# Attention scores in four row groups of 32 rows, and one predicated copy for all sixteen heads

## What was changed

The keys' block-diagonal matrix is built per group of 32 rows, which hold two heads: each of the two halves of the model dimension has four such groups. A score matmul takes 32 rows and 160 columns, and group i writes bank i, so eight matmuls replace four. The heads then lie in the order (group, half, head of the group), and the host permutes the value and output weights to match. One predicated copy reads all four banks. Bank 3 now belongs to the scores; the ten transposes of the probabilities go through bank 4 (four), bank 5 (four) and bank 4 again (two), in three calls, the last behind the logits. Tiles 0 and 1 start their scores only when all 16 tiles of x are transposed, and VectorE masks them after the second value block; GpSimd's bias additions and ScalarE's first exponentials are placed anew.

```diff
@@ -29,7 +29,9 @@
...
 HCH = HC * KP // P
 VW = DK + 1
-S_HEADS = 512 // KP
+RG = 4
+RH = HC // RG
+PR = P // RG
 NEG_FILL = -10000.0
 PAD_FILL = -3.0e38
@@ -41,7 +43,7 @@
...
 W_MAT = KC * FI
 
-L_COL = S_HEADS * KP
+L_COL = KC * RH * KP
 V_COLS = 512 // HCH // 16 * 16
 R_COL = 320
@@ -65,7 +67,9 @@
...
             return ctx.enter_context(nc.semaphore(name))
 
-        ps = [ctx.enter_context(nc.psum_tensor(f"ps{n}", [P, 512], F32)) for n in range(8)]
+        ps_low = ctx.enter_context(nc.psum_tensor("ps_low", [P, RG, 512], F32))
+        ps = [ps_low[:, n, :] for n in range(RG)]
+        ps += [ctx.enter_context(nc.psum_tensor(f"ps{n}", [P, 512], F32)) for n in range(RG, 8)]
@@ -101,7 +105,7 @@
         pt = [old(f"pt{n}", [P, 2 * HCH, P]) for n in range(2)]
         vb = old("vb", [P, B, KC, HCH, HC, VW])
-        kbd = old("kbd", [P, B * KC * HC * KP])
+        kbd = old("kbd", [P, B, KC, RH, KP])
         mask_all = old("mask_all", [P, NT, NK], U8)
         mask_now = old("mask_now", [P, 2, NK], U8)
...
@@ -451,10 +456,8 @@
             pool.wait_ge(dve_c, DVE_KT)
             for c in range(KC):
-                k0 = (KC + c) * HC * KP
-                pool.tensor_tensor(kbd[:, k0:k0 + HC * KP].rearrange("p (h k) -> p h k", h=HC),
-                                   kt[:, c, KP:2 * KP].unsqueeze(1).to_broadcast([P, HC, KP]),
-                                   blk[:, :].unsqueeze(2).to_broadcast([P, HC, KP]), ALU.mult).then_inc(kbd_done, 1)
+                pool.tensor_tensor(kbd[:, 1, c, :, :], kt[:, c, KP:2 * KP].unsqueeze(1).to_broadcast([P, RH, KP]),
+                                   blk2[:, :].unsqueeze(2).to_broadcast([P, RH, KP]), ALU.mult).then_inc(kbd_done, 1)
@@ -515,11 +518,10 @@
...
                     pool.tensor_tensor(xnow(t), xnow(t), gbo[:, :], ALU.add).then_inc(res_done, 1)
 
-            add_bias(0, 6)
+            add_bias(0, 12)
             subtract(0, 0)
-            add_bias(6, 10)
             subtract(1, 1)
-            add_bias(10, NT)
+            add_bias(12, NT)
@@ -617,7 +619,7 @@
...
 
             def probs(t, u, n):
-                bank, lo, cols = ((3, 0, 512), (4, 4, 512), (5, 8, 256))[n]
+                bank, lo, cols = ((4, 0, 512), (5, 4, 512), (4, 8, 256))[n]
                 act.wait_ge(pt_ps, 3 * t + (n + 1))
                 if has(t, 2):
@@ -696,12 +698,12 @@
...
                     transposed(2 * m + (u - 2), u)
                     normalise(2 * m + u, u)
-            exps(0, 0)
             for t in range(NT - 2, NT):
                 transposed(t - 2, t % 2)
...
             transposed(NT - 2, 0)
             transposed(NT - 1, 1)
+            exps(0, 0)
             for t in range(2, 2 * GT):
                 attend(t, t // GT, t % GT)
@@ -848,16 +850,19 @@
...
 
 
-            def probs_t(t, u):
-                pe.wait_ge(exp_done, t + 1)
-                for n, (bank, chunks) in enumerate(((3, (0, 1, 2, 3)), (4, (4, 5, 6, 7)), (5, (8, 9)))):
-                    if n == 2 and has(t, 2):
-                        pe.wait_ge(x2_done, t - 1)
+            def probs_t(t, u, n):
+                if n == 0:
+                    pe.wait_ge(exp_done, t + 1)
                     if has(t, 1):
                         pe.wait_ge(pt_done, 3 * t)
-                    for i, j in enumerate(chunks):
-                        mm = pe.transpose(ps[bank][:, i * P:(i + 1) * P], p_sb[u][:, j * P:(j + 1) * P], ident[:, :])
-                    mm.then_inc(pt_ps, 1)
+                if n == 1 and has(t, 2):
+                    pe.wait_ge(x2_done, t - 1)
+                if n == 2:
+                    pe.wait_ge(pt_done, 3 * t + 1)
+                bank, chunks = ((4, (0, 1, 2, 3)), (5, (4, 5, 6, 7)), (4, (8, 9)))[n]
+                for i, j in enumerate(chunks):
+                    mm = pe.transpose(ps[bank][:, i * P:(i + 1) * P], p_sb[u][:, j * P:(j + 1) * P], ident[:, :])
+                mm.then_inc(pt_ps, 1)
 
             def out_t(t, u):
@@ -882,14 +887,11 @@
             def scores(t, u, b):
                 pe.wait_ge(now_done, t + 1)
-                cut = S_HEADS * KP
                 for c in range(KC):
-                    k0 = b * (KC * HC * KP) + c * HC * KP
-                    pe.matmul(ps[c][:, 0:cut], lhsT=q_now[:, u, c, :], rhs=kbd[:, bass.ds(k0, cut)],
-                              start=True, stop=True)
-                    n = HC * KP - cut
-                    mm = pe.matmul(ps[2][:, c * n:(c + 1) * n], lhsT=q_now[:, u, c, :],
-                                   rhs=kbd[:, bass.ds(k0 + cut, n)], start=True, stop=True)
+                    for i in range(RG):
+                        rows = slice(i * PR, (i + 1) * PR)
+                        mm = pe.matmul(ps[i][:, c * RH * KP:(c + 1) * RH * KP], lhsT=q_now[rows, u, c, :],
+                                       rhs=kbd[rows, b, c, :, :].rearrange("p h k -> p (h k)"), start=True, stop=True)
                 mm.then_inc(s_ps, 1)
@@ -924,7 +926,8 @@
...
                 u = r % 2
                 if has(t, 2):
-                    probs_t(t - 2, u)
+                    probs_t(t - 2, u, 0)
+                    probs_t(t - 2, u, 1)
                 if has(t, 0) and has(t, 1):
                     pe.wait_ge(s_copied, t)
@@ -933,6 +936,8 @@
...
                         pe.wait_ge(lg_copied, g - 1)
                     logits(t - 5, 1 - u, (r - 5) % GT)
+                if has(t, 2):
+                    probs_t(t - 2, u, 2)
                 if has(t, 0):
                     if r == 3 and has(t, 2 * GT):
@@ -959,12 +964,13 @@
...
             project_k()
             project_q(1, 0, 0, ((0,), (1,)))
-            pe.wait_ge(kbd_done, B * KC)
-            attend(0, 0, 0, 0, 0)
             project_q(1, 1, 0, ((2,), (3, 4)))
-            attend(1, 0, 1, 0, 0)
             project_q(2, 0, 1, ((0,), (1,)))
             project_q(2, 1, 1, ((2,), (3, 4)))
+            pe.wait_ge(kbd_done, B * KC)
+            pe.wait_ge(xnt_done, NT)
+            attend(0, 0, 0, 0, 0)
+            attend(1, 0, 1, 0, 0)
             for c in range(KC):
                 project_q(3, c)
@@ -979,11 +985,13 @@
...
 
             for t in (NT - 2, NT - 1):
-                probs_t(t, t % 2)
+                probs_t(t, t % 2, 0)
+                probs_t(t, t % 2, 1)
                 if t == NT - 2:
                     logits(t - 3, 1, GT - 1)
                 else:
                     pe.wait_ge(xn2t_done, t - 2)
+                probs_t(t, t % 2, 2)
                 out_t(t - 1, 1 - t % 2)
                 pe.wait_ge(on_done, t)
@@ -1143,9 +1151,9 @@
...
                 settle()
                 for c in range(KC):
-                    dve.tensor_tensor(kbd[:, c * HC * KP:(c + 1) * HC * KP].rearrange("p (h k) -> p h k", h=HC),
-                                      kt[:, c, 0:KP].unsqueeze(1).to_broadcast([P, HC, KP]),
-                                      blk[:, :].unsqueeze(2).to_broadcast([P, HC, KP]), ALU.mult).then_inc(kbd_done, 1)
+                    dve.tensor_tensor(kbd[:, 0, c, :, :], kt[:, c, 0:KP].unsqueeze(1).to_broadcast([P, RH, KP]),
+                                      blk2[:, :].unsqueeze(2).to_broadcast([P, RH, KP]), ALU.mult)\
+                        .then_inc(kbd_done, 1)
@@ -1171,6 +1179,7 @@
...
                 step(dve.tensor_copy(ctx_rep[:, :, :, r:r + n], ctx_raw[:, :, :, 0:n]))
             step(dve.tensor_scalar(bc[:, 0, :], bc[:, 0, :], 0.25, None, ALU.mult))
+            step(dve.tensor_reduce(blk2[:, :], blk[:, :].rearrange("p (i h) -> p h i", h=RH), AX_X, ALU.add))
             assert n_c[0] == DVE_CTX
             moments(2)
@@ -1186,16 +1195,9 @@
...
                 dve.wait_ge(mask_done, t + 1)
                 dve.sem_inc(dve_go, 1)
-                for c in range(KC):
-                    dve.copy_predicated(s_sb[u][:, c * HC:c * HC + S_HEADS, 0:NK],
-                                        mask_now[:, u, :].unsqueeze(1).to_broadcast([P, S_HEADS, NK]),
-                                        ps[c][:, 0:S_HEADS * KP].rearrange("p (h k) -> p h k", k=KP)[:, :, 0:NK])
-                n = HC - S_HEADS
-                for c in range(KC):
-                    cp = dve.copy_predicated(s_sb[u][:, c * HC + S_HEADS:(c + 1) * HC, 0:NK],
-                                             mask_now[:, u, :].unsqueeze(1).to_broadcast([P, n, NK]),
-                                             ps[2][:, c * n * KP:(c + 1) * n * KP]
-                                             .rearrange("p (h k) -> p h k", k=KP)[:, :, 0:NK])
+                cp = dve.copy_predicated(s_sb[u][:, :, 0:NK].rearrange("p (i h) k -> p i h k", i=RG),
+                                         mask_now[:, u, :].unsqueeze(1).unsqueeze(1).to_broadcast([P, RG, NH // RG, NK]),
+                                         ps_low[:, :, 0:L_COL].rearrange("p i (h k) -> p i h k", k=KP)[:, :, :, 0:NK])
                 cp.then_inc(s_copied, 1)
@@ -1323,9 +1325,10 @@
...
 
             for t in range(2):
-                attend(t, 0, t)
```

(11 more changed lines are left out.)

## The program it belongs to

```python
qh, kh, vh = proj(q, Wq, bq), proj(k, Wk, bk), proj(v, Wv, bv)      # B, 16, S, 16
scores = jnp.einsum('bhqd,bhkd->bhqk', qh, kh) / SCALE
scores = jnp.where(mask[:, None, :, :], scores, NEG_FILL)
attn = jax.nn.softmax(scores, axis=-1)
out = jnp.einsum('bhqk,bhkd->bhqd', attn, vh)
out = out.transpose(0, 2, 1, 3).reshape(B, -1, D_MODEL)
return out @ Wo.T + bo
```

## Baseline

| | before |
|---|---|
| median of 3 runs | 552.02 us (551.01 to 554.51) |
| profiled execution | 548.84 us, span 547.2 us |
| PE busy | 496.1 us (91%) |
| DVE busy | 313.3 us (57%) |
| ACT busy | 231.6 us (42%) |
| POOL busy | 202.7 us (37%) |
| PE, DVE, ACT, POOL busy from 100 to 120 us | 19.55, 14.48, 12.71, 10.25 us |
| the same from 120 to 140 us | 19.14, 14.96, 12.42, 16.09 us |
| the same from 160 to 180 us | 13.70, 10.87, 9.95, 12.33 us |

### Its profile

How to read it: one execution, slowest core, us unless ns; L and a number is a source line. 1 busy time by engine, 2 the same in 40 slices (tenths; PEclk the granted TensorE clock), 3 DMA queues, 4 the chain that set the end, 5 groups by cost and what they waited for, 6 DMA issues and landing times.

```text
span 547.2 us, 10287 instructions
## 1 busy us (share of the span) xinstructions
PE 496.1 (91%) x3027; PEld 419.0 (77%) x3028; DVE 313.3 (57%) x754; ACT 231.6 (42%) x442; POOL 202.7 (37%) x194
## 2 busy tenths in 40 slices
PE   1898988899996579999999999999999999999990
PEld 0466867778885458898888888888888888888880
DVE  4785777877765555474366375357337536734340
ACT  2535855655665243353254253245225334422220
POOL 6496666558775742212121121213121211312121
PEclk9999999999999599999999999999999999999996
DMA  8910000026113336414433612530451344111101
GB/s 273 346 56 0 1 1 1 2 81 267 40 38 138 119 107 191 122 28 106 108 94 97 183 27 67 145 106 12 111 177 23 93 119 107 20 31 28 30 10 17
DMA packets 21143, 48.19 MB, mean 88 GB/s; under 512 B 3776, under 2 KB 15680, under 8 KB 17792
## 3 DMA queue, kind: packets, MB, share of 16 engines
q1 hardware_dynamic: 13536, 37.63, 20.9%
q0 software_dynamic: 7008, 9.34, 9.4%
q10 hardware_dynamic: 576, 0.95, 0.5%
HBM read 33.77 MB, written 14.66 MB: 88 GB/s over the span
## 4 chain that ended last, share of the span: by engine, by line
PE 72%; POOL 7%; DVE 7%; issue 6%; DMA 3%; ACT 2%; POOLq 1%; DVEq 0%; SPq 0%; ACTq 0%
PE ps L1021 35%; PE ps L1039 18%; PE ps L1028 6%; PE ps L920 4%; PE ps L799 3%; PE ps L888 2%; POOL xs L484 2%; POOL x_all L516 2%; POOL rstd L493 2%; PE ps L840 1%; PE ps L904 1%; POOL p_sb L470 1%; DMA x_all<-in_x 1%; PE ps L859 1%; DVE s_sb L1190 1%
## 5 line engine op out<-in xcount | busy, mean ns | idle before, releaser
L1021 PE MATMUL ps<-w_hi,xt 128*128 128x512 f32 x576 | 173.8, 403 | 2.8 <-DVE xt L1373 2.8
L564 POOL DMA_INDIRECT out<-y,idx x36 | 68.9, 1915 | 262.1 <-DVE idx L1410 262.1
L1021 PEld LDWEIGHTS ps<-w_hi,xt 128*128 128x128 f32 x576 | 103.8, 190 | 23.5 <-issue 3.8
L1039 PE MATMUL ps<-w_hi,ht 128*128 128x256 f32 x576 | 109.7, 284 | 1.2 <-DVE ht L1401 1.2
L1039 PEld LDWEIGHTS ps<-w_hi,ht 128*128 128x128 f32 x576 | 90.7, 189 | 1.4 <-ACT ht L745 1.4
L1021 PE MATMUL ps<-w_lo,xt 128*128 128x512 f32 x288 | 90.9, 397 | 0.0
L1039 PE MATMUL ps<-w_lo,ht 128*128 128x256 f32 x288 | 80.7, 280 | 0.0
L1397 DVE TENSOR_TENSOR hid<-sg,ps 128x512 f32<-128x512 f32 x72 | 49.5, 688 | 52.8 <-ACT sg L741 52.7
L741 ACT ACTIVATE sg<-ps 128x512 f32<-128x512 f32 x72 | 43.3, 601 | 69.7 <-PE ps L1021 69.7
L745 ACT CAST ht<-ps 128x512 fp32r<-128x512 f32 x72 | 42.1, 584 | 68.8 <-PE ps L1039 68.1
L1021 PEld LDWEIGHTS ps<-w_lo,xt 128*128 128x128 f32 x288 | 54.6, 190 | 13.1
(11 more groups left out here) (150 smaller groups left out, 655.2 us busy)
## 6 DMA issues: line engine op xcount, KB each, us to landing
w_raw<-in_wg_t SPq DMA_DIRECT2D x8, 1024.0 KB, 5.3
w_raw<-in_wu_t SPq DMA_DIRECT2D x8, 1024.0 KB, 5.0
w_raw<-in_wd_t SPq DMA_DIRECT2D x8, 1024.0 KB, 4.8
xs_t<-xs SPq DMA_DIRECT2D x37, 132.0 KB, 2.1
xs<-pad_rows SPq DMA_DIRECT2D x20, 132.0 KB, 6.5
x_all<-in_x SPq DMA_DIRECT2D x4, 512.0 KB, 7.2
out<-x_all SPq DMA_DIRECT2D x2, 1024.0 KB, 4.5
xs<-pad_rows POOLq DMA_DIRECT2D x6, 132.0 KB, 2.4
```

What stands on the lines that cost most here:

```text
L564: pool.indirect_dma_start(out_rows, bass.IndirectOffsetOnAxis(ap=idx[:, 0:1], axis=0), y[:, :], None, bounds_check=NTOK - 1, oob_is_err=False,
L1021: mm = pe.matmul(ps[2 * h + m][:, :], lhsT=xt[:, part, k * P:(k + 1) * P], rhs=w[:, m, c0:c0 + FI // 2], start=(k == 0 and part == 0 and w ...
L1039: mm = pe.matmul(ps[6][:, 0:D], lhsT=ht[:, part, j, :], rhs=w[:, 2, j * D:(j + 1) * D], start=(j == 0 and part == 0 and w is w_hi[u]), sto ...
```

## Forecast, written ahead of the run

The attention loop across TensorE and VectorE, with the scores on it, was taken to bound most tiles. Tiles 2-4 gain 2 us, 8-10 3, 11-15 2.5, together 7.5; less 1 at the start, about 6.5 faster: 545.5 us, range 539 to 553.

## On the chip

Slower: a run takes 0.94% more time than it did.

| | before | after |
|---|---|---|
| median of 14 runs each, taken side by side | 554.01 us (548.68 to 555.10) | 558.23 us (554.95 to 561.40) |
| ratio | | 1.0094, 95% interval 1.0059 to 1.0129 |
| profiled execution | 548.84 us, span 547.2 us | 555.54 us, span 553.9 us |
| PE busy | 496.1 us | 484.3 us |
| mean granted TensorE clock, profiled execution | 0.979 | 0.963 |

What follows compares the result with a forecast made beforehand.

Steps and rivals of the forecast that it cites:

- Row groups overlap: Attention scores: four row groups overlap, eight matmuls limited by issue; scores fall from about 2.4 to 1.2 us, 1.2 saved.
- The forecast's way to the slower side: Attention scores: row groups run one behind the other, scores keep 2.4 us, about 556 us; slower by over 1%: 0.13.
- One copy instead of four saves 0.3 us: Masked copies of the scores, 1.28 + 0.56 us: one copy saves the fixed part of three, 0.3 us.
- The second transposes cost 0.44 us on the loop: Attention loop: the second set of four transposes now waits for the residual too, 0.11 us each, 0.44 us added.
- Net gain of 1.0 to 1.1 us a step: Attention loop of 7.5 us per tile across TensorE and VectorE: savings less added transposes give 1.0 to 1.1 us per tile.
- Tiles 5 to 7 gain nothing: While VectorE splits the first weights, the loop runs over GpSimd's 2.50 us power operation and the residual, without scores: no gain.
- The start costs 1 us: Kernel start: first two tiles' scores wait for all transposes, GpSimd's two subtractions and next fill come later: 1 us lost.
- The expert stage is unchanged: Expert stage: no change in time expected.

## Looking back

### Why the prediction was wrong

I had forecast 545.5 us against 552.02, a gain of 6.5 us; measured was a loss of about 1%, 558.23 us beside 554.01. The main cause of the loss is TensorE's granted clock, and the forecast gain was missing because the shortened loop was not the only one that set the step. Shorter scores left the engine waiting, the clock fell to its lower level in the middle of the attention stage, and the values matmuls on the critical chain took 3.93, 3.49 and 4.53 us instead of 2.32; the three steps in which VectorE splits the first weights lost 5.8 us in the profiled execution. With matmuls added in the steps and in the start that nobody needs, the changed kernel took 552.64 us and stood level with the one before. With such matmuls in only the first two of those three steps, these took 9.07 us each at full clock and the third, left alone, 11.37.

**Row groups overlap: right, and sized too small.** I counted 1.2 us for the scores, from the issue of eight small matmuls; they took 0.83 instead of 2.4, so 1.6 us were saved. By the Trainium skill, "TensorE: Matmul & The Clock Gate", section "Part 3: Packing small matmuls — row/col tiling", four tiles of 32 rows gain 3.07 times for 512 columns; the trace agrees in kind, with 2.4 over 0.83, or 2.9 times, for f32 and 160 columns. The forecast's way to the slower side, groups that run one behind the other for 556 us, named nearly the measured time for a reason that did not occur: luck.

**One copy instead of four saves 0.3 us: too much.** The sum of the copies went from 1.84 to 1.6 us, but the four had overlapped, and from the start of the copy to the maxima behind it only 0.1 us was saved.

**The second transposes cost 0.44 us on the loop: right in kind.** They do wait for the residual. From the first transpose behind it to the scores it is 1.41 us instead of 0.85, 0.56 more.

**Net gain of 1.0 to 1.1 us a step: wrong, the first step that failed.** I subtracted the saving from a loop through scores, masked copy, maxima and residual, and took that loop for the only one. On that path the sum came out: in one tile, from the residual to the maxima, 5.72 us became 4.65, or 1.07 less. The step did not follow. I had read 7.5 us a tile; from residual to residual four of seven steps took 7.54 to 7.75 us before and 7.33 to 7.45 after, the other three 8.2 to 8.4 before and 8.1 to 8.4 after, together 1.3 us less in seven steps. A second loop has nearly the same length and no scores in it; the chain of waits of the changed kernel shows it:

```profile
149.41 0.53 POOL rstd L496
150.33 0.61 ACT xn L654
150.99 0.66 PE ps L801 x4
151.65 2.32 PE ps L922 x20
153.96 0.88 PE ps L906 x4
154.98 0.50 DVE x_all L1213
155.62 0.44 DVE stats L1217
156.71 0.58 POOL rstd L496
157.68 0.61 ACT xn L654
158.33 0.66 PE ps L801 x4
```

From one transpose of a normalised tile (150.99) to the next (158.33) it is 7.34 us, the whole step. The timeline of the kernel before had shown already that this loop had next to no room:

```profile
113.63 0.60 ACT L652 ACTIVATE xn<-x_all,shift,rstd 128x256 f32 x1 [1.40 <-POOL shift L496]
...
114.47 0.38 PE L799 MATMUL ps<-ident,xn 128*128 128x128 f32 x2
...
122.24 0.20 PEld L799 LDWEIGHTS ps<-ident,xn 128*128 128x128 f32 x2 [0.31 <-ACT xn L652]
```

In one tile the normalised tile was ready 0.24 us before its transposes began (114.23 and 114.47); in the next the weight load for them already waited for it. In TensorE's list the transposes of tile t-4 stood ahead of the values of t-2. Moved behind them, the kernel before took 547.67 us and the changed one 549.48. In the kernel before that is 1.9 us in two profiled executions of the same mean clock, more than the 1.3 us that the shorter scores had brought in the seven steps.

**Tiles 5 to 7 gain nothing: right in the reason, wrong in the number.** I had seen that this second loop, through GpSimd's slow power operation, ruled there, and did not carry it to the other steps. Nor did I ask what an engine does that is given less work and no earlier end: in the first of the three steps it waited 2.62 us ahead of the transposes instead of 1.91, the granted clock fell, and 28.1 us became 34.0. Two experiments gave the work back, three unneeded matmuls a step or 128-row scores in the new order; in both the three steps took 27.8 and 28.2 us at full clock. "TensorE: Matmul & The Clock Gate" of the Trainium skill says in "HAM oscillation — how this bites in real kernels" that a matmul loop with waits between its bursts can drop to the lower level again and again; that agrees with the clocks of 0.73, 0.57 and 0.50 in three successive steps.

**The start costs 1 us: 0.24 in the profiled execution, and incomplete.** The new start also leaves TensorE waiting; with extra matmuls only in the steps, the clock was 0.69 and 0.50 from 38 to 46 us in one execution and the first residual came 2.5 us later. In a kernel with the same extra work up to there and a clock of 1.00 in this stretch it came at 59.96 us, as in the changed one (59.94). With the start filled too, the median went from 556.17 to 552.64 us. With the scores by 128 rows in the new order, the clock was 0.71 from 50 to 54 us, in the start again.

**The expert stage is unchanged: nearly.** From the last row send to the end it is 1.4 us more, and 1.2 us had been lost between the attention steps and that send. The first gate and up projections of the stage took 4.05 us instead of 2.80, at a clock of 0.81 between 208 and 212 us.

What stays open: which wait takes the clock down in a given execution. The kernel with extra matmuls in steps 2 to 7 alone had low stretches in the steps without them and kept a range of 555.41 to 560.72 us. Idle time alone does not tell: in the seven steps behind the slow three the changed kernel kept TensorE busy for 44.57 of 54.20 us, and the clock stood at 1.00. Nor is it shown how much of the 5.6 us regained is due to the steps and how much to the start, or what the new order costs at full clock.

### What to carry to other kernels

Before subtracting a saving from a loop, look for the next longest loop through the same in-order engine: what stands ahead of the critical matmuls and waits for another engine can take the whole gain, and moving it can be worth more than shortening the work. The sign is in the trace before: how long the other loop's result lay ready before it was used. Where TensorE is cut down and its end does not come earlier, its idle time grows, and the granted clock has to be read in the same stretch of both traces; busy time saved there is no time saved. Matmuls that nobody needs are a cheap test of whether a loss is the clock's.

### What the runs showed of the hardware

- Eight f32 matmuls of 32 rows and 160 columns, in four row groups and four banks, took 0.83 us; eight of 128 rows and 160 columns took 2.41 us in the start of the kernel with row groups undone.
- Predicated copy of 1232 elements from four banks: 1.60 us on average, against 1.28 + 0.56 for the same elements in four from three banks; from the first start to the next operation 1.65 against 1.75.
- GpSimd's power operation on one column took 2.44 to 2.50 us in the three steps in which VectorE subtracts the weights, and 0.53 to 0.58 elsewhere; in the kernel before likewise, 2.51 and 0.57 us on average.
- At the lower clock twenty values matmuls (in records) took up to 4.53 us instead of 2.32, 1.95 times.
- Extra matmuls sped a kernel up: 558.23 us without (ratio to the kernel before 1.0094), 552.64 with 48 of them (1.0028).
